# Reordering the last steps of a sequence loop around three expert tiles that run early

## The edit

No instruction of computation is added or taken away; calls are moved:

- **PE.** `tokens_early` stands behind `project` of step 16 instead of before `turn_x1`. `turn_early(0)` stands behind all other work of step 17, `hide_early(0, *)` in step 18 behind `cross(15)`, `sum_up_early(0, *)` in step 19. Tile 1 is wholly behind the loop, before and behind the list of all tokens; tile 2 follows it.
- **VectorE.** `early_experts` moves from the end of step 14 to the end of step 15, right ahead of `early_tokens`. `sum_early(0)` and `sum_early(1)` stand later, behind the tail's table.
- **GpSimd.** The second gather moves behind both norms of step 16, to the third.
- **ScalarE.** Moves and activations of the early tiles follow the new order; `move_early(0)` stands last in step 17.
- **SyncE.** At step 15 only tile 0's two weights are loaded. Step 17 waits for the three gathers (`rows_e_loaded`), then loads tile 1's weights. `load_w1` 13, 14 and 15 move from steps 14, 15, 16 to steps 17, 18, 19; tile 2's weights stand behind the loop.

```diff
@@ sync: step @@
-                if b is not None and b >= 13:
-                    load_w1(b, 2 * (b - 7))
-                if 2 * pair + q == NB + 2:
-                    sp.wait_ge(ht_e_ps, 2)
-                    load_early_w1(2)
-                if 2 * pair + q == NB + 3:
-                    sp.wait_ge(f_e_ps, 1)
-                    load_early_w2(2)
+                if 2 * pair + q == NB + 1:
+                    sp.wait_ge(rows_e_loaded, 16 * EARLY)
+                    load_early_w1(1)
+                    load_early_w2(1)
+                if 2 * pair + q > NB:
+                    load_w1(2 * pair + q - 4, NB)
...
-                    for i in range(2):
-                        load_early_w1(i)
-                        load_early_w2(i)
+                    load_early_w1(0)
+                    load_early_w2(0)
...
+            sp.wait_ge(ht_e_ps, 2)
+            load_early_w1(2)
             sp.dma_start(shared[:, :], ins["b2"].to_broadcast([P, NE * D])).then_inc(loaded["b2"], 16)
             for e in (7, 5, 4, 6):
+                if e == 5:
+                    sp.wait_ge(f_e_ps, 1)
+                    load_early_w2(2)
@@ gpsimd: step @@
                     gather_early(0)
-                    gather_early(1)
...
                 if 2 * pair + q == NB:
+                    gather_early(1)
                     gather_early(2)
@@ scalar: step @@
-                if 2 * pair + q == NB + 2:
-                    relu_early(0, 1)
...
-                if 2 * pair + q == NB + 1:
-                    move_early(0)
                 if 2 * pair + q == NB + 2:
                     make_x2(pair, q)
+                if 2 * pair + q == NB + 3:
+                    relu_early(0, 1)
...
                 if 2 * pair + q == NB + 1:
+                    move_early(0)
+                if 2 * pair + q == NB + 2:
                     relu_early(0, 0)
...
@@ vector: step @@
-                if s == RANKED[EARLY_GROUP]:
+                if s == RANKED[EARLY_GROUP] + 1:
                     early_experts()
-                if s == RANKED[EARLY_GROUP] + 1:
                     early_tokens()
@@ tensor: step @@
-                    if s == NB:
-                        tokens_early()
...
                         project(s - 2)
+                    if s == NB:
+                        tokens_early()
...
                 if s == NB + 1:
                     project(NB - 1)
                     turn_x1(NB - 2)
-                    turn_early(0)
                     turn_x2(NB - 3)
-                    hide_early(0, 0)
                     cross(NB - 2)
                     logit(NB - 3)
-                    hide_early(0, 1)
+                    turn_early(0)
                 if s == NB + 2:
                     turn_x1(NB - 1)
-                    sum_up_early(0, 0)
+                    cross(NB - 1)
+                    hide_early(0, 0)
                     turn_x2(NB - 2)
-                    cross(NB - 1)
+                    hide_early(0, 1)
+                    logit(NB - 2)
                     rank_group(RANKED.index(s))
-                    logit(NB - 2)
-                    sum_up_early(0, 1)
-                    turn_early(1)
-                    hide_early(1, 0)
                 if s == NB + 3:
                     turn_x2(NB - 1)
-                    hide_early(1, 1)
+                    sum_up_early(0, 0)
                     logit(NB - 1)
-                    sum_up_early(1, 0)
+                    sum_up_early(0, 1)
...
-            sum_up_early(1, 1)
-            turn_early(2)
-            hide_early(2, 0)
+            turn_early(1)
+            hide_early(1, 0)
+            hide_early(1, 1)
...
             last.then_inc(token_ps, 1)
+            sum_up_early(1, 0)
+            sum_up_early(1, 1)
+            turn_early(2)
+            hide_early(2, 0)
             hide_early(2, 1)
```

## What the kernel has to compute

```python
x = _layernorm(x + _L0_attn_ref(x, ...))     # long convolution by FFT, gate, projection 512 -> 256
x = _layernorm(x + _L0_xattn_ref(x, ctx))    # projection of the normed x, plus a decayed context sum
x = _layernorm(x + _L0_ffn_ref(x, ...))

def _L0_ffn_ref(x, Wr, br, W1, b1, W2, b2):  # 8 experts, 256 -> 1024 -> 256
    xf = x.reshape(-1, D)
    expert_idx = jnp.argmax(xf @ Wr.T + br, axis=-1)
    h = jax.nn.relu(jnp.einsum('td,efd->etf', xf, W1) + b1[:, None, :])
    y = jnp.einsum('etf,edf->etd', h, W2) + b2[:, None, :]
    return y[expert_idx, jnp.arange(xf.shape[0])].reshape(B, S, D)
```

## The kernel as it stood

| | |
|---|---|
| median of 3 runs (lowest to highest) | 353.58 us (352.66 to 354.1) |
| the profiled execution, its own time | 353.74 us |
| its span, first to last instruction | 351.9 us |
| PE busy, share of the span | 324.8 us, 92% |
| DVE, POOL, ACT busy | 213.4, 200.7, 151.0 us |
| chain that ended last, by engine | PE 72%, DVE 10%, issue 6%, POOL 4%, DMA 3%, ACT 3% |
| mean granted TensorE clock | 0.972 of full |

### One profiled run, no edit

One profiled execution on the slowest core, in us unless ns is written; L12 is line 12 of the kernel. 1 busy time (PEld: TensorE's weight loads), 2 busy tenths in 40 slices (PEclk: granted clock), 3 DMA queues, 4 the chain that ended last, 5 costly groups with the idle time before them and its releaser, 6 DMA issues.

```text
span 351.9 us, 6577 instructions
## 1 busy us (share of the span) xinstructions
PE 324.8 (92%) x1923; PEld 256.4 (73%) x1924; DVE 213.4 (61%) x499; ACT 151.0 (43%) x383; POOL 200.7 (57%) x325
## 2 busy tenths in 40 slices
PE   7999989998999999999986599989999999999970
PEld 2555555556777887777864588879999999999950
DVE  6999995535876888789893033673244443344431
ACT  3888863347434543344533053333343234422320
POOL 4789990335687667786658021341774565465652
PEclk9999999999999999999988599999999999999996
DMA  6920002404467556664479317860210100101120
GB/s 165 366 52 4 0 0 75 145 0 130 126 205 218 175 168 176 209 194 128 142 260 389 134 34 302 339 251 2 74 48 18 43 30 19 41 27 36 33 46 22
DMA packets 19999, 42.43 MB, mean 121 GB/s; under 512 B 3761, under 2 KB 10905, under 8 KB 18554
## 3 DMA queue, kind: packets, MB, share of 16 engines
q1 hardware_dynamic: 17370, 37.32, 32.7%
q0 software_dynamic: 1872, 4.59, 4.4%
q10 hardware_dynamic: 720, 0.08, 0.2%
HBM read 37.16 MB, written 5.34 MB: 121 GB/s over the span
## 4 chain that ended last, share of the span: by engine, by line
PE 72%; DVE 10%; issue 6%; POOL 4%; DMA 3%; ACT 3%; SPq 0%; ACTq 0%; POOLq 0%; DVEq 0%
PE ps L1803 15%; PE ps L1822 15%; DVE stage_b L1123 8%; PE ps L1601 7%; PE ps L1623 6%; PE ps L1490 5%; PE ps L1539 4%; PE ps L1540 4%; PE ps L1646 4%; PE ps L1679 2%; DMA early<-x_early,early 2%; PE ps L1650 2%; DMA w<-in_x_t 1%; PE ps L1658 1%; PE ps L1790 1%
## 5 line engine op out<-in xcount | busy, mean ns | idle before, releaser
L1803 PEld LDWEIGHTS ps<-stage_b 128*128 128x128 f32 x480 | 55.8, 192 | 2.3 <-issue 1.6
L1803 PE MATMUL ps<-stage_b 128*128 128x128 f32 x480 | 56.2, 275 | 1.2 <-ACT stage_b L1063 1.2
L1822 PE MATMUL ps<-w,stage_b 128*128 x240 | 54.4, 380 | 0.9 <-DVE stage_b L1429 0.9
L1822 PEld LDWEIGHTS ps<-w,stage_b 128*128 128x128 f32 x240 | 44.4, 190 | 6.7 <-issue 1.3
L1271 DVE TENSOR_TENSOR stage_b<-ps,w 112x512 f32<-112x512 f32 x64 | 39.7, 683 | 13.4 <-PE ps L1540 11.3
L713 POOL TENSOR_TENSOR stage_b<-stage_b 112x512 f32<-112x512 f32 x16 | 21.4, 1337 | 39.5 <-DVE stage_b L1271 27.3
L1601 PEld LDWEIGHTS ps<-consts,stage_b 112*128 112x128 f32 x256 | 31.3, 193 | 8.9 <-issue 6.6
L1054 ACT ACTIVATE stage_b<-ps,b 128x128 f32<-128x128 f32 x120 | 32.6, 382 | 5.6 <-issue 5.6
L1063 ACT ACTIVATE stage_b<-ps 128x256 f32<-128x256 f32 x16 | 6.1, 383 | 64.4 <-PE ps L1790 64.4
L1601 PE MATMUL ps<-consts,stage_b 112*128 112x112 f32 x256 | 31.5, 277 | 1.7 <-POOL stage_b L714 1.7
L783 POOL DMA_INDIRECT stage_b<-x_rows,stage_b x18 | 28.3, 1571 | 6.8 <-issue 5.2
(11 more groups left out here) (217 smaller groups left out, 599.5 us busy)
## 6 DMA issues: line engine op xcount, KB each, us to landing
w<-in_w SPq DMA_DIRECT2D x16, 512.0 KB, 4.5
w<-in_w SPq DMA_DIRECT2D x7, 1024.0 KB, 7.3
w<-in_w SPq DMA_DIRECT2D x16, 256.0 KB, 3.1
stage_b<-in_ctx SPq DMA_DIRECT2D x16, 224.0 KB, 3.2
stage_b<-in_w SPq DMA_DIRECT2D x3, 1024.0 KB, 7.4
w<-in_x_t SPq DMA_DIRECT2D x4, 448.0 KB, 7.2
stage_b<-in_x SPq DMA_DIRECT2D x16, 112.0 KB, 2.9
x_rows<-stage_b SPq DMA_DIRECT2D x16, 112.0 KB, 1.9
```

Source lines behind the costliest of these rows:

```text
L1803: last_ = m.matmul(ps[:, 2 * par + f // 4, (f % 4) * P:(f % 4 + 1) * P], w1_now[par][:, k, f * P:(f + 1) * P], rows_t[:, par, k * P:(k + 1 ...
L1822: last_ = m.matmul(ps[:, 4 + par, 0:D], h_t[:, par, f * P:(f + 1) * P], w2[:, e, f, :], start=(f == 0), stop=(f == FT - 1))
```

## Timing with the edit

New time over old: 0.989, so faster.

The changed kernel takes 349.5 us (median of 4 runs, 349.2 to 349.8) against 353.3 us before (4 runs, 352.7 to 354.1): a ratio of 0.989 [0.987, 0.992]. In two further comparisons on other chips the same kernel gave 349.8 and 349.1 us, ratios 0.987 [0.982, 0.991] and 0.988 [0.985, 0.990]. The forecast was 349.0 us, range 346.8 to 351.9. The profiled execution took 349.82 us with a span of 347.9.

What follows compares the result with a forecast made beforehand. PE was taken to be bound by waiting for the early gathers, which land behind SyncE's loads. Piece 2 (3.3 us) and piece 3 (1.3) give 4.6: 353.74 becomes 349.1, median 349.0 us, range 346.8 to 351.9.

Steps and rivals of the forecast that it cites:

- the rival in which the gathers land as late as before: Early gathers still take 6.1 to 6.9 us to land behind tile 0's loads: 352.8 to 353.6 us; chance 0.15.
- Piece 1: Up to the gathers: gather 0 issued at about 185.25 us instead of 185.70, gather 2 at 190.65 instead of 191.10.
- counts nothing by itself: Moving early_experts saves PE up to 1.5 us, but PE then only arrives earlier at the wait for the gathers.
- TensorE's arrival: PE done with turn_x2(13), cross(14) and logit(13) by 192.1 us, before the gathers land for turn_early(0).
- Piece 2: The third gather lands in 3.3 us with free DMA engines; turn_early(0) starts at 194.0 instead of 197.29, giving 3.3 us.
- DMA share near 0 in 190 to 194: Sign that the forecast is right: DMA engines nearly idle then, tile 0's loads being done by 188.5 to 190.
- Piece 3: From turn_early(0) to the expert loop: 32.2 us instead of 33.50, giving 1.3 us.
- The two new holes: PE waits behind turn_early(0), before turn_x1(15) and cross(15): 1.1 and 0.6 us, 1.7 together.
- The low clock through tile 0: Rival: PE stays at 1.2 GHz from cross(15) to turn_early(1), 8.4 us more, 357.4 us; chance 0.05.
- the first wait: In the kernel before, PE waits 1.66 us for GpSimd before sequence 15's inverse transform at 180.72; 3.4 us at half clock follow.

Runs made afterwards that it cites:

- e1: Changed kernel with tile 1's weights and the three load_w1 pieces loaded ahead of the gathers again: 353.2 us, ratio 0.998 to the kernel before.
- e3: Changed kernel with early_experts back at the end of VectorE's step 14: 350.1 us, ratio 0.987 to the kernel before.
- a0: The changed kernel itself, measured again on another chip: 349.8 us, ratio 0.987 to the kernel before.
- e8: Kernel before with the changed loads, second gather, table and token sums moved, but the old emptying order on TensorE, ScalarE and VectorE: 352.6 us, ratio 0.998.
- e2: Kernel before with only SyncE's loads of tile 1's weights and load_w1 moved behind the gathers: 353.5 us, ratio 0.994.
- e4: Changed kernel with 20 extra bf16 products on constants in TensorE's holes around tile 0, results unread: 348.6 us, ratio 0.983 to the kernel before.
- e5: Changed kernel with sequence 15's transposes and copies ahead of tile 0's on TensorE and ScalarE: 347.5 us, ratio 0.980 to the kernel before.
- after: The changed kernel itself in its first comparison: 349.5 us, ratio 0.989 to the kernel before.
- a1: The changed kernel itself, measured a third time on another chip: 349.1 us, ratio 0.988 to the kernel before.
- e7: Changed kernel with the second gather right behind the first again, ahead of GpSimd's two norms: 350.8 us, ratio 0.989 to the kernel before.

## Looking back

### Why the prediction was right

**The bound** was the landing of the gathers behind SyncE's loads, as said: e1 puts the loads back and gets 353.2 us, inside the 352.8 to 353.6 of the rival in which the gathers land as late as before. That rival was priced well; the change just doesn't fall under it.

**Piece 1, up to the gathers.** Inverse transform at 179.42 without a wait (said: 179.2). VectorE's list at 184.94 (184.65), gather 0 at 185.60 (185.25), third gather at 190.95 (190.65): each 0.3 late, of which 0.2 is the later start of the whole execution (71.75 against 71.52). That the table's move "counts nothing by itself" came out in the time of e3, but not for the reason given. By itself it counts 1.4 us at tile 0, because the early tiles' sums now stand behind the projection, and a late `project(14)` delays the list. The run without the move won that back by a clock that held. The prediction took the 3.25 us from table to list over from the kernel before; it didn't follow the move of `tokens_early` on TensorE as a wait of VectorE's list.

TensorE's arrival was the step that was off most: 192.1 said, 194.0 measured. The clock fell at 190.7, so that `cross(14)` and `logit(13)` took 3.4 us. In a0, where it held until 196, TensorE was there at 192.0 and waited 1.22 us. The slow steps cost nothing, since the gathers landed only then: 0.26 us of wait are left. The margin of 1.9 us that the forecast saw there was in this execution a tie.

**Piece 2, the landing.** 3.3 us said, 3.26 measured, and 2.7 to 2.8 in a0 and e8. The reason is weaker than told. The loads of tile 0 were to be done by 188.5 to 190; the DMA share is still 0.93 in 190 to 192 and falls to 0.39 in 192 to 194, since 188 to 192 moved 316 to 328 GB/s, not 408. The third gather was issued into nearly full engines and still landed in half the time of the earlier trace rows, presumably because only the end of tile 0's loads stood ahead of it and not another 2.5 MB. So the number was met on a premise, free engines at 190.65, that did not hold, and how close it came is luck. "DMA share near 0 in 190 to 194" was a sign that failed while the number held. The Trainium skill ("DMA: Bandwidth & Descriptors", Anatomy of one DMA) gives 2.0 us plus the bytes at 436 GB/s, 2.3 us for these 128 KB as an estimate: the shortest landings here, 2.7 us, come near to it, and the rows of the loop were the better guide for the rest.

**Piece 3, tile 0 to the loop.** 32.2 us said, 32.94 measured, and the walk can be checked step by step against the timeline above. `turn_x1(15)` 1.65 behind tile 0 (said: 1.46) and `cross(15)` 2.73 (2.45): 0.28. The clock was at half for 4.0 us behind `cross(15)`, from 196.99 to about 201, not 3.4: 0.3. A hole of 0.29 before `turn_x2(15)` that I had covered by the hidden layer: 0.29. The rest of the walk, some 25 us, is right to 0.2. The two new holes were foreseen (0.96 and 0.45 for 1.1 and 0.6); that turning two steps round would win some 2 us here wasn't. The loop starts at 227.20, 1.0 later than said; behind it the span is 0.4 us shorter than before (120.7 against 121.1), a term that the forecast put at nothing, and the profiled time is 0.7 above its sum (349.8 against 349.1).

The term that was mis-sized is the order's own worth. Piece 3 gave it 1.3 us as a difference of two walks, 33.50 less 32.2. Against the old order with the old loads that is the right sum. But e8 shows that the old order with the new loads takes 35.26, not 33.50: of the 1.8 us between them 1.1 is the wait for the loop's token rows, which is not in the trace of before and which the displaced loads bring (e2, where nothing else was changed, has 0.5). So the new order is worth 2.3 us from tile 0 to the loop, 1.8 to 1.9 over both marks and some 3.5 us in the medians; without it about half of the gain by the marks, and three quarters by the medians, would have been given back. The forecast checked that the displaced weights come in time for their users; it did not ask whom they would hold up.

**The low clock through tile 0** (slower, 357.4 us) didn't come, but its mechanism is real: the changed kernel has 10 us at half, of which 4.0 lie behind `cross(15)`. That rival was to decide from 6.3 us over the forecast's 3.4 on; its own division, 4.6 us of gain at half a us each, gives 9.2, so it was further off than it says. One reading beside it is loose: 3.4 us is how long the clock was at half after the first wait; it came back at about 185.6 (0.60 in 184 to 186), 4.9 us after TensorE's restart at 180.72. The filled holes give 1.9 us back. The Trainium skill's section that stands with that rival ("TensorE: Matmul & The Clock Gate", A second HAM failure mode) describes short idles that make the clock swing, not a clock that stays down; e4 agrees in kind, since in the changed kernel no hole was longer than 0.96 us between 187.7 and 197, and filling them kept the clock at 2.4 GHz. Against a firm rule stand e3 and e5, whose clocks held with holes of the same size.

### What to carry to other kernels

When loads are moved out of the way of a transfer, ask where they will stand then, and who fetches something at that time: here the moved loads made the next gather land late and the loop wait for it (1.1 us in e8, 0.5 in e2), where the steps that lead to it were not moved ahead as well. Each half of a change, with the rest but without the other half, can be worth about a fifth of the whole (0.2% of 1.1 to 1.3% here), so undoing one part says what that part is worth beside the others, not by itself. And where an engine's stream has a copy that waits for a DMA ahead of one that is ready, turn them round: that took two moved lines here and gave 2.3 us in the medians, of which the marks give 1.5 to 1.8 to the order.

### What the runs showed of the hardware

- The spread of equal programs comes in lumps of 2 to 3 us, and a trace shows where one lies: the clock at 0.63 in 8 to 12 us (e5; e2's first 20 us read 0.91 instead of 1.00), at half for some 10 us around tile 0 (after, a1, e7, e1) or for 3.4 (a0), or at 0.57 at the last tile (e4). Marks on the timeline leave out those that lie outside them; what is left between three executions of the same program is 1.1 us (154.36 to 155.45), and smaller differences between single executions say nothing.
- In a0 the same program as in the changed kernel kept the full clock up to 196 us and was at half only in 196 to 199; its third gather landed in 2.7 us instead of 3.26. So neither is fixed by the instructions alone.
- The third gather of 128 rows landed in 2.7 to 3.3 us when the loads ahead of it were ending or had ended (DMA share 0.11 to 0.97 in the two microseconds of its issue: a0, e2, e8, after, e4), and in 6.2 to 6.4 behind 2.5 MB more of them (before, e1).
